# Plain fp32 first projections from one affine activation, keys left in PSUM, per-tile row statistics, and a reordered bidirectional scan

**Profiler page.** One profiled execution on the slowest core, in us unless ns is written; L12 is line 12 of the kernel. 1 busy time (PEld: TensorE's weight loads), 2 busy tenths in 40 slices (PEclk: granted clock), 3 DMA queues, 4 the chain that ended last, 5 costly groups with the idle time before them and its releaser, 6 DMA issues.

```text
span 86.3 us, 1314 instructions; the slowest of 8 cores (84.5 to 86.3 us)
## 1 busy us (share of the span) xinstructions
PE 74.8 (87%) x448; PEld 65.7 (76%) x448; DVE 54.8 (63%) x139; ACT 44.2 (51%) x85; POOL 39.7 (46%) x45
## 2 busy tenths in 40 slices
PE   0499989999839829999699799999999999999980
PEld 0377947999528506788496499999999999999970
DVE  3744689898999999802979990977463954300120
ACT  5007017489990799921980798883022187273000
POOL 1287536740878389992083579699020030000000
PEclk9999999999999997599999999999999999999999
DMA  0771069999800000000000000000000000010111
GB/s 1 85 273 25 18 185 266 180 274 312 273 17 8 0 0 0 4 0 0 4 0 0 0 8 0 0 0 0 0 0 0 8 0 0 0 46 0 46 46 46
DMA packets 2214, 4.58 MB, mean 53 GB/s; under 512 B 593, under 2 KB 1427, under 8 KB 2208
## 3 DMA queue, kind: packets, MB, share of 16 engines
q1 hardware_dynamic: 2016, 4.40, 18.9%
q0 software_dynamic: 192, 0.10, 0.6%
HBM read 4.40 MB, written 0.39 MB: 56 GB/s over the span
## 4 chain that ended last, share of the span: by engine, by line
PE 66%; DVE 10%; ACT 9%; issue 6%; POOL 4%; DMA 2%; POOLq 0%; DVEq 0%; ACTq 0%
PE ps_o L941 14%; PE ps_t L898 9%; PE ps_c L840 5%; PE ps_t L941 5%; PE ps_c L836 4%; PE ps_c L837 3%; PE ps_o L840 3%; PE ps_c L831 3%; PE ps_c L834 3%; PE ps_c L832 3%; POOL ev L272 2%; PE ps_t L823 2%; DMA ids<-in_ids 2%; PE ps_c L898 2%; DVE act_b L564 2%
## 5 line engine op out<-in xcount | busy, mean ns | idle before, releaser
L253 POOL TENSOR_TENSOR rstd<-var_arg,minus_half 128x2 f32<-128x2 f32 x8 | 5.7, 714 | 14.4 <-DVE var_arg L526 12.0
L898 PE MATMUL ps_t<-still 128*128 128x512 f32 x20 | 7.6, 547 | 3.4 <-DVE still L714 3.4
L898 PEld LDWEIGHTS ps_t<-still 128*128 128x128 f32 x20 | 5.2, 272 | 4.6 <-DVE still L714 3.4
L941 PE MATMUL ps_o<-vf_w,work 128*128 128x192 f32 x48 | 8.3, 327 | 0.0
L424 ACT ACTIVATE work<-ps_c,vecs 128x256 f32<-128x256 f32 x12 | 5.7, 474 | 4.8 <-PE ps_c L837 3.5
L941 PEld LDWEIGHTS ps_o<-vf_w,work 128*128 128x128 f32 x48 | 7.7, 190 | 0.0
L304 POOL DMA_INDIRECT h<-in_table,rows x4 | 4.4, 1093 | 3.9 <-issue 3.9
L421 ACT ACTIVATE work<-ps_c,bias_kf 128x256 f32<-128x256 f32 x12 | 5.4, 471 | 0.9
L266 POOL TENSOR_TENSOR kf_w<-raw_kf,kf_w 128x768 fp32r<-128x768 f32 x2 | 3.8, 1888 | 3.8 <-ACT kf_w L352 3.8
L290 POOL TENSOR_SCALAR resid<-h,rstd,shift 128x192 f32<-128x192 f32 x4 | 4.9, 1243 | 1.2 <-DVE shift L702 1.2
L364 ACT ACTIVATE act_a<-ps_t,vecs 128x256 fp32r<-128x256 f32 x3 | 1.4, 474 | 7.2 <-PE ps_t L824 7.2
(11 more groups left out here) (209 smaller groups left out, 246.4 us busy)
## 6 DMA issues: line engine op xcount, KB each, us to landing
raw_kf<-in_w_kf SPq DMA_DIRECT2D x1, 768.0 KB, 4.6
raw_in<-in_w_in SPq DMA_DIRECT2D x1, 768.0 KB, 9.1
raw_qkv<-in_w_qkv SPq DMA_DIRECT2D x1, 640.0 KB, 5.0
vf_w<-in_w_vf SPq DMA_DIRECT2D x1, 576.0 KB, 11.0
out_w<-in_w_out SPq DMA_DIRECT2D x1, 576.0 KB, 12.1
out<-resid SPq DMA_DIRECT2D x4, 96.0 KB, 1.6
wo_w<-in_w_wo SPq DMA_DIRECT2D x1, 288.0 KB, 7.6
raw_rf<-in_w_rf SPq DMA_DIRECT2D x1, 192.0 KB, 6.5
```

Source lines behind the costliest of these rows:

```text
L253: g.tensor_tensor(rstd[:, e, k, :], var_arg[:, e, k, :], minus_half[:], ALU.pow)\
L898: mm(bank, still[:, 0:P], still[:], start=True, stop=True)
L941: ins = mm(o, hid[:, m, j * P:(j + 1) * P], w[:, m, :], start=(m == 0), stop=(m == NH - 1))
```

**Timings so far.**

| | before |
|---|---|
| median of 3 runs | 88.8 us (88.39 to 88.89) |
| span of the profiled execution, slowest core | 86.3 us (cores: 84.5 to 86.3) |
| TensorE busy | 74.8 us (87%) |
| VectorE busy | 54.8 us (63%) |
| ScalarE busy | 44.2 us (51%) |
| GpSimd busy | 39.7 us (46%) |
| granted TensorE clock, mean per core | 0.980 on cores 2, 3, 5, 6; 1.000 on the others |

**Reference program.**

```
h = weight[ids]                                   # (512, 192) on each core
x = layernorm(h); g = layernorm(x) * ln1_w + ln1_b
k, v, r = g @ Wk_a.T, g @ Wv_a.T, sigmoid(g @ Wr_a.T)
y = bi_wkv(decay / 512, first / 512, k, v)        # forward scan, backward scan, centre; max-stabilised
x = x + (r * y) @ Wo_a.T
g = layernorm(x) * ln2_w + ln2_b
x = x + sigmoid(g @ Wr_f.T) * (square(relu(g @ Wk_f.T)) @ Wv_f.T)
h = h + x
h = h + gelu(layernorm(h) @ in_weight.T + in_bias) @ out_weight
```

**Change tried.** The first projections are plain fp32 matmuls on `x_a` and `x_b`, which carry scale and bias of the layer norm already; the rounding into high and low parts goes, as do all bias matmuls (also those of the second layer norm, whose activations now carry their bias as well). Keys are written by TensorE to PSUM and scanned from there; the stacked reversed keys come from a matmul with reversed columns. Statistics and normalising go tile by tile, with two powers in one GpSimd instruction. The first residual moves from GpSimd to VectorE, the low part of `kf_w` ahead of the value products. The slot order is F, G, S, and each slot's denominator and numerator are scanned one behind the other. The identity adds of the A denominator are 512 columns wide. The reciprocal is multiplied with the gate while the numerators are summed. Of the 28 matmuls on zeros the first 12 become 20, and the 8 before the first transposes and the 8 around the transposes of `mix0` are gone. The transfer of `raw_kf` is issued before the gathers have landed.

```diff
@@ sync
             sp.dma_start(ident[:], ident_in_dram).then_inc(ident_in, 16)
+            sp.dma_start(raw_kf[:], w_kf).then_inc(kf_in, 16)
             sp.wait_ge(gathered[NT - 1], 16)
-            sp.dma_start(raw_kf[:], w_kf).then_inc(kf_in, 16)
@@ gpsimd
-            inv_sqrt("qkv0", 1)
-            inv_sqrt("qkv1", 1)
-            inv_sqrt("qkv0", 0)
-            inv_sqrt("qkv1", 0)
-            first_residual(0)
-            weigh_values(0)
-            first_residual(1)
-            weigh_values(2)
-            weigh_state(0, st_den, "F_den", 0)
-            weigh_values(1)
-            weigh_state(0, st_num, "F_num", 0)
-            weigh_state(0, st_den, "F_den", 1)
-            weigh_state(0, st_num, "F_num", 1)
-            weigh_centre(centre_a, "A_centre", vA, half(0))
-            weigh_centre(centre_s, "S_centre", vS, half(0))
-            weigh_centre(centre_a, "A_centre", vA, half(1))
-            weigh_state(1, st_den, "G_den", 1)
-            weigh_state(1, st_num, "G_num", 1)
+            first_inv_sqrt("tiles01")
+            first_inv_sqrt("tile2")
+            first_inv_sqrt("tile3")
             low_part(kf_w, raw_kf, kf_high, kf_low, 0)
             low_part(kf_w, raw_kf, kf_high, kf_low, 1)
+            weigh_values(0)
+            weigh_values(1)
+            weigh_state(0, st_den, "F_den")
+            weigh_values(2)
+            weigh_state(0, st_num, "F_num")
+            weigh_centre(centre_a, "A_centre", vA, slice(None))
+            weigh_state(1, st_den, "G_den")
+            weigh_centre(centre_s, "S_centre", vS, half(0))
+            weigh_state(1, st_num, "G_num", half(0))
@@ scalar
+            act.wait_ge(x_turned, 2)
+            affine(x_a[:, half(0)], turned_a[0][:, half(0)], slice(0, P), LN1_W).then_inc(xa_ready, 1)
+            affine(x_b[low, half(0)], turned_b[0][up, half(0)], up, LN1_W + 1).then_inc(xb_ready, 1)
+            affine(x_b[up, half_rev(0)], turned_b[0][up, half(0)], up, LN1_W + 1).then_inc(xr_ready, 1)
+            act.wait_ge(x_turned, 4)
+            affine(x_a[:, half(1)], turned_a[1][:, half(1)], slice(0, P), LN1_W).then_inc(xa_ready, 1)
+            act.wait_ge(kf_in, 16)
+            high_parts(kf_w, raw_kf, kf_high)
             decay_factors(0)
+            decay_factors(1)
+            act.wait_ge(value_filled, 1)
+            take(vA[:], value_a)
             decay_factors(2)
...
+            def mix_activation_a(h):
+                c = half(h)
+                act.wait_ge(t_filled, nth(LN, f"mix{h}"))
+                affine(mix_a[:, c], ln_banks()[0][:, c], slice(0, P), LN2_W).then_inc(mix_a_ready, 1)
+                act.wait_ge(mix_a_ready, h + 1)
+                a.activation(act_a[:, 0, c], mix_a[:, c], ACT.Identity).then_inc(high_ready, 1)
@@ vector
+            first_maxima_f(0)
+            low, up = slice(0, CB), slice(CB, P)
+            dve.wait_ge(x_turned, 4)
+            affine(x_b[low, half(1)], turned_b[1][up, half(1)], up, LN1_W + 1).then_inc(x1_ready, 1)
+            affine(x_b[up, half_rev(1)], turned_b[1][up, half(1)], up, LN1_W + 1).then_inc(x1_ready, 1)
+            first_residual(2)
+            first_residual(3)
+            first_maxima_f(1)
             distance(0)
-            take_bias(2, slice(2, 5))
+            maxima(1)
+            distance(1)
             maxima(2)
             distance(2)
+            common_maximum_a()
+            weight_argument("F")
             scan_den(0)
-            maxima(1)
-            distance(1)
+            common_maximum_s()
+            weight_argument("S")
             scan_num(0)
-            common_maximum_a()
-            common_maximum_s()
-            weight_argument("F")
-            weight_argument("S")
+            scan_den(1)
+            scan_num(1)
             scan_den(2)
             scan_num(2)
-            scan_den(1)
             weigh_state_s(st_den, "S_den")
-            scan_num(1)
+            gain("A")
             weigh_state_s(st_num, "S_num")
-            weigh_state_g(st_den, "G_den")
-            weigh_state_g(st_num, "G_num")
+            weigh_state_g(st_num, "G_num", half(1))
+            gain("B")
             gate_values("B")
-            divide("B")
             gate_values("A0")
-            divide("A0")
             gate_values("A1")
-            divide("A1")
@@ tensor
-            keep_warm(ps_t[:, 1, :], 12)
+            keep_warm(ps[:, 5], 20)
+            turn_tokens(0)
+            turn_tokens(1)
             pe.wait_ge(qkv_in, 16)
+            keys_a(0)
+            turn_tokens(2)
+            turn_tokens(3)
+            keys_a(1)
+            keys_s()
+            projection_a(value_a, VA)
+            projection_b(value_a, VA, value_filled)
+            projection_a(value_rec_b, VB_RB)
+            projection_b(value_rec_b, VB_RB, value_rec_filled)
...
+            projection_a(rec_a, RA)
+            projection_b(rec_a, RA, rec_filled)
...
             for j in range(NT):
                 attention_out(j)
-            keep_warm(ring_bank("kf0.0"), 7)
             transposes("mix0")
-            keep_warm(ring_bank("kf0.0"), 1)
```

More of the change, by code:

```diff
@@ L32, in tower @@
     HT = T // 2
[L33 to L40, removed]
-    SLOTS = ["F", "G", "S"]
[L42 to L46, removed]
+    assert T == 512 and C == 192 and CB == 64 and HID == 6 * P and w_qkv.shape[1] == KB_BOTH + P
+    LN = ["mix0", "mix1", "ffn0", "ffn1"]
+    SLOTS = ["F", "G", "S"]
+    TOKENS = ["tiles01", "tile2", "tile3"]
+    VARIANCES = TOKENS + LN
+    TAKEN = ["vA", "vB", "vB_rev", "rA", "rB", "rB_rev"]
+    MAXIMA = ["F_first", "F", "G", "S"]
+    DISTANCES = ["F", "G", "S"]
+    FACTORS = ["F_in", "F_keep", "G_in", "G_keep", "S_in", "S_keep"]
+    VALUES = ["F", "G", "S"]
+    STATES = ["F_den", "F_num", "G_den", "G_num", "S_den", "S_num"]
+    WEIGHTS = ["F", "G", "A_centre", "S_centre", "S"]
     ARGUMENTS = ["F", "S"]
-    POOL_PRODUCTS = ["F_den0", "F_num0", "F_den1", "F_num1", "A_centre0", "S_centre", "A_centre1", "G_den1", "G_num1"]
-    DVE_PRODUCTS = ["S_den", "S_num", "G_den0", "G_num0"]
-    SUMS = ["B", "A0", "A1"]
+    POOL_PRODUCTS = ["F_den", "F_num", "A_centre", "G_den", "S_centre", "G_num0"]
+    DVE_PRODUCTS = ["S_den", "S_num", "G_num1"]
+    DENS = ["A", "B"]
+    NUMS = ["B", "A0", "A1"]
     OUTS = ["attn0", "attn1", "attn2", "attn3", "chan0", "chan1", "chan2", "chan3"]
@@ L282, in weigh_centre @@
                 pool.wait_ge(w_ready, nth(WEIGHTS, name))
-                g.tensor_tensor(dst[:, c], weight[:, WEIGHTS.index(name), c], value[:, c], ALU.mult)\
+                g.tensor_tensor(dst[:], weight[:, WEIGHTS.index(name), c], value[:, c], ALU.mult)\
                     .then_inc(prod_ready, 1)
[L286 to L292, removed]
             def square(h):
@@ L356, in high_parts @@
                     high_part(dst, raw, high, part)
-            def round_high(event):
-                e, banks, c = LN.index(event), ln_banks(event), half(int(event[-1]))
-                act.wait_ge(t_filled, e + 1)
-                for part, (dst, r) in enumerate(((act_a[:, 0, c], slice(0, P)), (act_b[64:128, c], slice(64, P)))):
-                    col = norm_scale(event, part)
-                    a.activation(dst, banks[part][r, c], ACT.Identity,
-                                 scale=1.0 if col is None else vecs[r, col:col + 1]).then_inc(high_ready, 1)
@@ L419, in take_ring @@
                 if event[:2] == "kf":
-                    act.wait_ge(kf_bias_ready, 1)
-                    a.activation(hid[:, m, half(h)], bank[:, 0:HT], ACT.Relu, bias=bias_kf[:, m:m + 1])\
-                        .then_inc(relu_ready, 1)
+                    a.activation(hid[:, m, half(h)], bank[:, 0:HT], ACT.Relu).then_inc(relu_ready, 1)
                 else:
@@ L473, in _ @@
                 take_ring(f"kf0.{m}")
-            round_high("mix1")
+            mix_activation_a(1)
             take_ring("gate0")
@@ L511, in tile_mean, with tile_statistics @@
-            def tile_mean(event, i, taken):
-                dve.wait_ge(dve_step, taken)
-                return step(v.bn_aggr(mean_var[:, LN.index(event), i, :], stats[:, i, :]))
+                    v.tensor_tensor(dst[:, 2 * part + 1, :], raw[:, part, :],
+                                    dst[:, 2 * part, :].bitcast(F32), ALU.subtract).then_inc(low, 1)
+            def tile_statistics(src, j):
+                return step(v.bn_stats(stats[:, j, :], src[:, j, :]))
+            def tile_mean(which, j, read):
+                dve.wait_ge(dve_step, read)
+                return step(v.bn_aggr(mean_var[:, which, j, :], stats[:, j, :]))
@@ L516, in variances, with first_variances @@
+            def first_variances(h, cols, last):
+                dve.wait_ge(dve_step, last)
+                var = mean_var[:, 0, 2 * h + cols.start:2 * h + cols.stop, 1]
+                v.tensor_scalar(var_arg[:, h, 0, cols], var, EPS, None, ALU.add)
```

(181 more changed lines are left out.)

468 lines of the change are left out of this document (174 added, 294 removed).

**Effect.** New time over old: 1.105, so slower.

The kernel after takes 97.9 us (median, 97.09 to 97.98), the kernel before 88.8 us (88.39 to 89.03). The ratio is 1.105, with a 95% interval of 1.096 to 1.113: slower by 9.1 us.

A forecast was written before the change was run, and what follows sets the result against it. Up to attention's output matmuls at 42.76 us a chain through all engines was taken to bind, behind it TensorE. Gains of 2.0 + 3.3 = 5.3, less 1.8 given back: 88.8 - 5.3 + 1.8 = 85.3 us, range 82.5 to 88.0.

The forecast's parts named there:

- The transfer of `kf_w` ahead of the gathers: At the start: the gathers running beside the early weight transfer were expected to give back 0.3 us.
- two ScalarE steps, 0.5 us: Before the mix matmuls: two dependent ScalarE steps were expected to give back about 0.5 us.
- 0.5 saved in bias matmuls: Set against the ScalarE steps: the gate's bias matmuls, now gone, were expected to save about as much.
- First distance 2.0 us earlier: Start of attention: first distance ends at about 16.7 instead of 18.71 us, through no key copy, no rounding and earlier scanning.
- 3.3 us from the gap at the end of attention: End of attention: 3.3 us gained of VectorE's 4.11 us wait for TensorE's adds, with one product per part left.
- 1.5 us for the clock: Before the mix stage: the clock stays lower a few microseconds more, giving back about 1.5 us.
- The forecast's own path to a slower kernel: Low clock from the adds well into the channel mix doubles some 7 us of matmuls; about 90 us; chance of slower 0.09.

**Why the prediction was wrong.**

Forecast was 85.3 us, faster by 3.5; measured 97.9, slower by 9.1. The direction was wrong. Two parts of the change make up the loss, and with these two alone undone ("both corrections" below) the kernel took 88.3 us, 0.997 of the time before (0.991 to 1.002).

**The transfer of `kf_w` ahead of the gathers: priced at 0.3 us, costs about 4.** With it alone put back behind the gathers the kernel took 93.3 instead of 97.9 us; with the mix activations already in PSUM, putting it back was worth 3.8 (92.1 to 88.3). The first statistics on gathered rows began at 10.81 us with it and at 7.16 in the kernel before; the median gather took 4.5 us to land instead of 2.5. Moved alone in the kernel before, it cost 2.8 us (91.6 against 88.8). I took 768 KB of weights as harmless because nobody waits for them, and did not ask what lies on the same 16 DMA engines at that moment: the rows on which everything waits. The Trainium skill ("DMA: Bandwidth & Descriptors", Queues, rings and completion order) says that each DMA engine goes in turn round the queues that have work, a packet at a time. The later landing agrees in its direction; no run here shows the turns themselves.

**The split of the mix activations: priced at two ScalarE steps, 0.5 us, costs about 5.** This is the main cause. The activation with its bias was put in SBUF, and VectorE's cast and subtractions then had all operands there. Beside a GpSimd step a subtraction took 1.10 us where it takes 0.42 alone, the cast 1.39 and the last subtraction 2.02 us; on both halves TensorE waited for them, and its clock fell after each wait (mean 0.81 from 50 to 68 us on the slowest core). With the same steps in the same order on activations kept in PSUM, each took 0.42 or 0.43 us beside the same GpSimd steps and the kernel took 92.1 us in place of 97.9; averaged over the eight cores the stretch from the first matmul on `kf_w` to the first on `vf_w` became 4.7 us shorter (15.5 to 10.8), nearly all of the 5.0 by which the mean spans differ. The kernel after itself shows how sharp the effect is: on two of its cores the last subtraction started 0.12 and 0.18 us ahead of the GpSimd step and took 0.43 and 0.42 us, and the stretch took 13.0 us; on the other six it started behind, took 1.99 to 2.02 us, and the stretch took 16.3 to 16.4. With the transfer already put back, the same edit was worth 5.0 us (93.3 to 88.3). I counted instructions and not where their operands lie. The split without the block also costs a little more than forecast: 0.5 us for the ScalarE steps was set against 0.5 saved in bias matmuls, but on cores at clock 1.000 the stretch from the output matmuls to the first on `vf_w` takes 15.6 us before and 16.5 with both corrections, 0.9 net. The Trainium skill ("SBUF — State Buffer", Who interferes with whom) says that a VectorE instruction with two SBUF inputs contends with a GpSimd instruction that reads SBUF, and that copies and scalar operations in a two-port mode do as well; the one that comes second waits for the whole of the other. The traces agree: the subtraction of 61.46 us ends at 63.48, just behind GpSimd's step at 63.20.

**First distance 2.0 us earlier: it came 5.1 us later (23.84 against 18.71), and 1.0 earlier at best once the gathers were in time.** Besides the late rows (3.65 us) the same block stands here. The first residuals, moved to VectorE and placed ahead of the second half of the first scan, meet GpSimd's low part of `kf_w`, moved to the same moment: 2.16 us for two steps that take 0.67 alone. With both corrections one core of eight still met it (2.29 us) and ended its first distance at 19.53 us, 0.8 later than 18.71; the other seven ended it at 17.67 to 18.62, against 18.59 to 18.89 in the kernel before. Of two cores of that execution at full clock, one with the block and one without, the output matmuls began at 39.68 and 37.85 us. With the residuals moved away as well, the first distance ended at 17.74 us on the slowest core. The forecast named the fp32 matmuls and the residuals on VectorE but gave them no price, and it left out the chain by tiles (power, transpose, affine).

**3.3 us from the gap at the end of attention: about 2.2 came, and not out of the wait.** At full clock the stretch from the first distance to the output matmuls took 22.4 us in the kernel before (18.64 to 41.04) and 20.2 us with both corrections (19.53 to 39.68), 2.2 us less. The wait of 4.11 us was read on a core whose clock had fallen there; on the four cores of the same execution at clock 1.000 it is 2.41 or 2.42 us. With both corrections such a core still waits, 2.28 us for the reciprocal and 1.06 for the last sums. What shrank is the work behind the last wait, as the forecast said: from its end to the output matmuls 2.4 us before (38.65 to 41.04) and 1.0 with both corrections (38.68 to 39.68). Where the rest of the 2.2 us comes from was not taken apart.

**1.5 us for the clock: it fell more often than expected, but filling the gap at the start won nothing.** TensorE stood still from 9.7 to 13.7 us and then ran at 1.2 GHz (granted clock 0.50) until 27 us. With 18 more matmuls on zeros in that gap the clock stayed at 1.00 and a pair of key matmuls took 0.67 instead of 1.19 us, and the kernel took 98.1 us: the blocked residuals held the scan up until the same moment, 22.36 against 22.29 us, and the clock then fell at 36 to 41 us instead (mean 0.66). The forecast's own path to a slower kernel, a clock that is low from the last adds through the output matmuls, is not what happened: from 27 to 50 us it was 1.00. The forecast also took it that no matmuls on zeros stand ahead of the mix stage; the 8 of the kernel before are still there.

**What was right and did not show.** The restructuring is worth something: of the cores at clock 1.000, the four before took 84.5 to 84.7 us, the four with both corrections 82.1, 82.4, 82.8 and 83.9. But the time is that of the slowest core, and there a core with clock 0.941 took 86.3 us, as much as the slowest before; the median is 88.3 against 88.8 us. Whether matmuls on zeros in the right places would turn these 1 to 2 us into time was not tried.

**What to carry to other kernels.**

Before a transfer is issued earlier, look at what it runs beside: if a gather on which everything waits is in flight, the weights go behind it, even where their queue is idle (worth 2.8 to 4.6 us here). When work moves between VectorE and GpSimd, or a VectorE operand from PSUM to SBUF, lay the two engines' lists side by side in time: here a step of 0.4 us in SBUF, started 0.07 us behind a GpSimd step of 1.8 us, lasted 2 us, and keeping one operand in PSUM removed it. Fill an idle stretch of TensorE only once what waits behind it is known; a clock that is up gains nothing when another engine sets the next start.

**What the runs showed of the hardware that I had not expected.**

- Reading PSUM slows the cast a little and frees it: 0.30 us from SBUF where it started ahead of GpSimd's next large step, 0.43 us from PSUM, 1.39 us from SBUF where it started behind a GpSimd step of 768 columns.
- It is the second to start that waits: VectorE's pair of residuals took 0.67 us when it had ended before GpSimd's step began, and 2.29 us when GpSimd began between the two.
- GpSimd's step was no longer where it came first: 1.83 us for the low part of `in_w` in both kernels, with VectorE standing still and without. Where VectorE came first it took 1.95 and 2.02 us.
- After one stop of 4.00 us the granted clock was 0.50 (1.2 GHz) for over 13 us (13.6 to 27.0), with TensorE busy for 11.92 of the 13.40 us.
